# Batched cross-attention with layer norm: earlier projections, one norm on another engine, a store on a second queue

### What does this kernel compute?

```python
qs = (x @ wq).reshape(Bq, Lq, H, HD).transpose(0, 2, 1, 3)       # x, c: 32 x 256 x 256, H = HD = 16
ks_ = (c @ wk).reshape(Bq, Lk, H, HD).transpose(0, 2, 1, 3)
vs = (c @ wv).reshape(Bq, Lk, H, HD).transpose(0, 2, 1, 3)
scores = einsum('bhqd,bhkd->bhqk', qs, ks_) / sqrt(HD)
scores = where(mask[:, None, :, :], -inf, scores)                # true = key left out
attn = einsum('bhqk,bhkd->bhqd', softmax(scores), vs)
out = attn.transpose(0, 2, 1, 3).reshape(Bq, Lq, H * HD) @ wo + x
return (out - mean(out)) / sqrt(var(out) + 1e-5) * gamma + beta
```

### What was edited?

The two halves of the second query projection go into `p_w`, one ahead of the first max pass and one behind it. The first value projection goes ahead of the first turn, and with it its copies ahead of the first exponentials. The key projection of the second piece stays whole, and half of the third query projection follows it. The fourth query projection and the first output projection move one unit forward, and the second value projection goes from unit 2 to unit 4. The norm of batch 1 goes from GpSimd and ScalarE to VectorE, which does it just ahead of the residual of batch 2; GpSimd still makes its `rstd`. ScalarE issues the last store, and SyncE orders the others anew. The load of `xT1` goes ahead of that of `m_look`. In the run-time test of the mask, the turned minimum goes to `sc` instead of `p_w`. `query_bank(b)` replaces `p_p` wherever the query projections are written or read. The waits of the way with several blocks change accordingly and are left out here.

```diff
-        def key_bank(n, p):
-            return p_p if (n, p) == (0, PIECES - 1) else p_w
-
-        def value_bank(n, p):
-            return p_w if (n, p) == (0, 0) else p_p
-
+        def query_bank(b):
+            return p_w if b == 1 else p_p
 ...
-        K_AT, V_AT = 0, 2
-        Q_AT = {1: 2, 3: 3}
-        OUT_AT = {4: 0, 5: 1}
-        NORMAL_AT = {5: 0, 6: 1}
+        K_AT, V_AT = 0, 4
+        Q_AT = {1: 2, 2: 3}
+        OUT_AT = {3: 0, 5: 1}
+        NORMAL_AT = {5: 0}
+        MASK_AT = {3: 3}
         AHEAD_AT = UNITS - 2
+        BY_POOL = (0, 2)
 ...
+            load_xT(1)
             sp.dma_start(m_look[:, :], mask_t[1:GROUPS].rearrange("g c r -> (g c r)")
                          .rearrange("(p f) -> p f", p=P)).then_inc(s_look_in, 16)
-            load_xT(1)
 ...
-                for b in range(LAST):
-                    sp.wait_ge(s_y_early, b + 1)
-                    sp.dma_start(o_v[b], y[b][:, :, :]).then_inc(s_stored, 16)
-                for t in range(QT):
-                    sp.wait_ge(s_y, t + 1)
-                    sp.dma_start(o_v[LAST, :, t, :], y[LAST][:, t, :]).then_inc(s_stored, 16)
+                sp.wait_ge(s_y_early, 1)
+                sp.dma_start(o_v[0], y[0][:, :, :]).then_inc(s_stored, 16)
+                sp.wait_ge(s_y, QT)
+                sp.dma_start(o_v[1], y[1][:, :, :]).then_inc(s_stored, 16)
+                sp.wait_ge(s_y, QT + 1)
+                sp.dma_start(o_v[LAST, :, 0, :], y[LAST][:, 0, :]).then_inc(s_stored, 16)
+                sp.wait_ge(s_y_early, 2)
+                sp.dma_start(o_v[2], y[2][:, :, :]).then_inc(s_stored, 16)
 ...
-                    if b != LAST:
+                    if b in BY_POOL:
 ...
-                    if b != LAST:
+                    if b in BY_POOL:
                         pool.tensor_tensor(shift[b][:, :], neg_mean[b][:, :], rstd[b][:, :], ALU.mult).then_inc(s_shift, 1)
-                        pool.wait_ge(s_shift, b + 1)
+                        pool.wait_ge(s_shift, BY_POOL.index(b) + 1)
 ...
-                for b in range(LAST):
-                    power(b)
-                    times_gamma(b)
-                    if b == LAST - 1:
-                        power(LAST)
-                    plus_beta(b)
+                power(0)
+                times_gamma(0)
+                plus_beta(0)
+                power(1)
+                power(2)
+                times_gamma(2)
+                power(LAST)
+                plus_beta(2)
 ...
+            round_q(1, range(2))
             copy_max(0)
-            round_q(1, [1])
+            copy_v(1, 0, 0)
             exps(0)
 ...
-                        mask_rows(3, range(2))
+                    if u in MASK_AT:
+                        mask_rows(MASK_AT[u], range(2))
 ...
-                    copy_v(blocks, 0, 0, [0])
                     copy_max(1)
-                    copy_v(blocks, 0, 0, [1])
 ...
                 normalise(LAST - 1)
+                act.wait_ge(s_y, 2 * QT)
+                act.dma_start(out.rearrange("b (p t) d -> b p t d", t=QT)[LAST, :, 1, :],
+                              y[LAST][:, 1, :]).then_inc(s_stored, 16)
 ...
-            dve.tensor_reduce(least_all[:, :], p_w[0:1, 0:P], AX.X, ALU.min).then_inc(s_look, 1)
+            dve.tensor_reduce(least_all[:, :], sc[0:1, PG - 1, 0:P], AX.X, ALU.min).then_inc(s_look, 1)
             dve.wait_ge(s_look, 2)
             dve.tensor_scalar(one_block[:, :], least_all[:, :], TRUE_PAIR, None, ALU.is_ge).then_inc(s_one_block, 1)
-            round_q(1, 0)
             copy_q(1)
             own_max(1)
 ...
+                def scale(b, t):
+                    dve.wait_ge(s_centred, (QT if b == LAST else 0) + t + 1)
+                    dve.wait_ge(s_rstd, b + 1)
+                    dve.scalar_tensor_tensor(y[b][:, t, :], z_of(b, t), rstd[b][:, t:t + 1], beta_sb[:, :],
                                              ALU.mult, ALU.add).then_inc(s_y, 1)
+
+                def finish(b):
+                    for t in range(QT):
+                        centre(b, t)
+                    for t in range(QT):
+                        scale(b, t)
 ...
                         if u == UNITS - 1:
+                            finish(1)
                             residual(LAST - 1)
 ...
-                for t in range(QT):
-                    centre(t)
-                for t in range(QT):
-                    scale(t)
+                finish(LAST)
 ...
                 i = count(blocks, n, p)
                 pe.wait_ge(s_ctx[n][p], 16)
                 pe.wait_ge(s_wv, 16)
                 if i == 1:
-                    pe.wait_ge(s_look, 2)
+                    pe.wait_ge(s_q_full[0], 1)
                 elif (n, p) == (0, PIECES - 1):
-                    pe.wait_ge(s_q_full[2], 1)
+                    pe.wait_ge(s_z, 1)
                 else:
-                    pe.wait_ge(s_q_full[1], 1)
 ...
+                    last = pe.matmul(p_p[:, 0:D], cT[:, n, p, t, :], wv_sb[:, t, :], start=(t == 0), stop=(t == DT - 1))
                 last.then_inc(s_v_proj, 1)
-            def project_q(b, blocks):
 ...
                 if b == 1:
-                    pe.wait_ge(s_q_full[0], 1)
+                    pe.wait_ge(s_kT, 1)
                 elif b == 2:
-                    pe.wait_ge(s_kT, len(projected(blocks)))
+                    pe.wait_ge(s_v_copied, len(projected(blocks)) - 1)
                 elif b == 3:
-                    pe.wait_ge(s_v_copied, len(projected(blocks)))
+                    pe.wait_ge(s_q_full[2], 1)
 ...
             project_q(0, 1)
+            project_q(1, 1, [0])
             max_first(0)
-            project_q(1, 1)
+            project_q(1, 1, [1])
             pe.wait_ge(s_const, N_MAIN)
-            pe.wait_ge(s_kT, 1)
             pe.wait_ge(s_look, 1)
-            pe.transpose(p_w[0:1, 0:P], least_row[:, :], ident[:, :]).then_inc(s_look_turned, 1)
+            pe.transpose(sc[0:1, PG - 1, 0:P], least_row[:, :], ident[:, :]).then_inc(s_look_turned, 1)
+            project_v(1, 0, 0)
             turn_max(0, 0)
+            pe.wait_ge(s_look, 2)
             scores(0, 0, 1)
+            pe.wait_ge(s_max_rows, 1)
             max_first(1)
-            project_v(1, 0, 0)
 ...
                         elif u:
                             pe.wait_ge(s_rough, u)
+                        else:
+                            pe.wait_ge(s_kT, len(projected(blocks)))
 ...
-                        pe.wait_ge(s_z, b)
+                        pe.wait_ge(s_v_copied, len(projected(blocks)))
 ...
-                    if u == K_AT:
-                        project_k(blocks, 0, 1)
                     if u == V_AT:
                         project_v(blocks, 0, 1)
                     if u in Q_AT:
-                        project_q(Q_AT[u], blocks)
+                        project_q(Q_AT[u], blocks, [1] if blocks == 1 and Q_AT[u] == 2 else range(NG))
 ...
-                    project_k(blocks, 0, 1, [0])
+                    project_k(blocks, 0, 1)
                     turn_max(1, 1)
-                    project_k(blocks, 0, 1, [1])
+                    project_q(2, blocks, [0])
```

More of the change, by code:

```diff
@@ L356, in power @@
                     pool.wait_ge(s_rstd, b + 1)
-                    if b != LAST:
+                    if b in BY_POOL:
                         pool.tensor_tensor(shift[b][:, :], neg_mean[b][:, :], rstd[b][:, :], ALU.mult).then_inc(s_shift, 1)
-                        pool.wait_ge(s_shift, b + 1)
+                        pool.wait_ge(s_shift, BY_POOL.index(b) + 1)
                 def times_gamma(b):
                     pool.wait_ge(s_affine, 32)
-                    pool.wait_ge(s_normal, QT * (b + 1))
+                    pool.wait_ge(s_normal, QT * (BY_POOL.index(b) + 1))
                     pool.tensor_tensor(y[b][:, :, :], y[b][:, :, :],
                                        gamma_sb[:, :].unsqueeze(1).to_broadcast([P, QT, D]), ALU.mult).then_inc(s_scaled, 1)
-                    pool.wait_ge(s_scaled, b + 1)
+                    pool.wait_ge(s_scaled, BY_POOL.index(b) + 1)
                 def plus_beta(b):
@@ L370, in plus_beta @@
                                        beta_sb[:, :].unsqueeze(1).to_broadcast([P, QT, D]), ALU.add).then_inc(s_y_early, 1)
-                    pool.wait_ge(s_y_early, b + 1)
+                    pool.wait_ge(s_y_early, BY_POOL.index(b) + 1)
                 for n in range(1, blocks):
@@ L431, in copy_k @@
                 act.activation(kT[(i - 1) % 2][:, :, :, :],
-                               key_bank(n, p)[:, 0:NG * PB * BK].rearrange("p (g b c) -> p g b c", g=NG, b=PB),
+                               p_w[:, 0:NG * PB * BK].rearrange("p (g b c) -> p g b c", g=NG, b=PB),
                                ACT.Copy).then_inc(s_kT, 1)
@@ L439, in round_q, with copy_v @@
                     r = HALF[half]
-                    act.activation(q_mask[half][r, b, :, :], p_p[r, :].rearrange("p (g s) -> p g s", g=NG),
```

(72 more changed lines are left out.)

### What did one profiled run look like?

One profiled execution on the slowest core, in us unless ns is written; L12 is line 12 of the kernel. 1 busy time (PEld: TensorE's weight loads), 2 busy tenths in 40 slices (PEclk: granted clock), 3 DMA queues, 4 the chain that ended last, 5 costly groups with the idle time before them and its releaser, 6 DMA issues.

```text
span 61.0 us, 1294 instructions; the slowest of 8 cores (59.6 to 61.0 us)
## 1 busy us (share of the span) xinstructions
PE 49.7 (81%) x445; PEld 36.0 (59%) x445; DVE 38.2 (63%) x80; ACT 31.7 (52%) x62; POOL 31.7 (52%) x46
## 2 busy tenths in 40 slices
PE   2999999599999999999999999999999189900000
PEld 2787985586967587567677686786565056400000
DVE  4890047986985268669069369969974649591400
ACT  5910060826765947889977903909902963510000
POOL 4200039999939989986000000081985498378600
PEclk9999999999999999999999999999999999995555
DMA  0796999997986993000000000000004001300072
GB/s 0 184 226 126 291 283 277 228 230 167 338 240 92 37 58 28 0 0 0 11 0 0 5 0 5 0 11 0 0 0 172 0 5 63 120 5 0 16 257 87
DMA packets 3978, 5.43 MB, mean 89 GB/s; under 512 B 768, under 2 KB 2048, under 8 KB 3968
## 3 DMA queue, kind: packets, MB, share of 16 engines
q1 hardware_dynamic: 3968, 5.31, 37.0%
HBM read 4.26 MB, written 1.05 MB: 87 GB/s over the span
## 4 chain that ended last, share of the span: by engine, by line
PE 57%; POOL 21%; issue 7%; DVE 4%; ACT 3%; ACTq 1%; POOLq 0%; DVEq 0%
PE p_p L768 12%; PE mx L719 10%; PE mx L785 7%; PE p_w L868 7%; POOL y L369 6%; POOL y L364 6%; PE sc L808 5%; POOL rstd L354 5%; PE mx L794 3%; ACT y L496 3%; PE p_p L883 3%; PE p_w L736 2%; PE sc L811 2%; POOL var_eps L352 2%; PE p_p L736 1%
## 5 line engine op out<-in xcount | busy, mean ns | idle before, releaser
L294 POOL TENSOR_TENSOR k_hi<-kT,head_rows 64x512 fp32r<-64x512 f32 x7 | 7.7, 1093 | 6.8 <-ACT kT L431 6.4
L591 DVE TENSOR_REDUCE neg_max<-mx 128x16 f32<-128x1024 f32 x8 | 9.8, 1223 | 2.0 <-PE mx L785 2.0
L466 ACT ACTIVATE probs<-sc 128x1024 f32<-128x1024 f32 x8 | 8.2, 1021 | 4.0 <-PE sc L814 3.9
L768 PE MATMUL p_p<-xT,wq_sb 128*128 128x256 f32 x32 | 7.7, 382 | 0.0
L719 PE MATMUL mx<-neg_max 128*128 128x256 f32 x16 | 6.5, 581 | 1.2 <-DVE neg_max L548 1.2
L637 DVE TENSOR_TENSOR miss<-p_w,guess 128x256 f32<-128x256 f32 x7 | 3.0, 425 | 7.1 <-ACT guess L491 7.0
L785 PE MATMUL mx<-k_hi,q_mask 128*128 128x256 f32 x32 | 6.2, 314 | 0.8 <-DVE q_mask L574 0.8
L351 POOL TENSOR_SCALAR neg_mean<-moments 128x2 f32<-128x2 f32 x3 | 0.8, 262 | 11.3 <-DVE moments L660 11.1
L768 PEld LDWEIGHTS p_p<-xT,wq_sb 128*128 128x128 f32 x32 | 5.8, 190 | 0.8
L496 ACT ACTIVATE y<-z,shift,rstd 128x256 f32<-128x256 f32 x6 | 3.3, 593 | 5.6 <-POOL shift L358 5.6
L785 PEld LDWEIGHTS mx<-k_hi,q_mask 128*128 128x128 f32 x32 | 4.5, 188 | 2.2 <-DVE q_mask L574 1.2
(11 more groups left out here) (95 smaller groups left out, 93.1 us busy)
## 6 DMA issues: line engine op xcount, KB each, us to landing
xT<-x_t SPq DMA_DIRECT2D x4, 256.0 KB, 5.6
x_in<-x SPq DMA_DIRECT2D x4, 256.0 KB, 7.5
out<-y SPq DMA_DIRECT2D x3, 256.0 KB, 2.1
cT<-ctx_t SPq DMA_DIRECT2D x2, 128.0 KB, 3.4
wk_sb<-wk SPq DMA_DIRECT2D x1, 256.0 KB, 2.7
wq_sb<-wq SPq DMA_DIRECT2D x1, 256.0 KB, 5.5
wv_sb<-wv SPq DMA_DIRECT2D x1, 256.0 KB, 4.7
wo_sb<-wo SPq DMA_DIRECT2D x1, 256.0 KB, 4.3
```

Of the source, the lines that this page charges most:

```text
L294: return pool.tensor_tensor(to, keys[r, :, b % PB, :].unsqueeze(2).to_broadcast([r.stop - r.start, NG, HH, BK]), head_rows[r, :].unsqueeze ...
L466: act.activation(probs[n % 2][:, :, :], sc[:, :, 0:S], ACT.Exp, scale=SCALE).then_inc(s_exp, 1)
L591: dve.tensor_reduce(neg_max[n % 2][:, :, :, 0], mx[:, :, :].rearrange("p t (h c) -> p t h c", c=BK), AX.X, ALU.max, negate=True).then_inc( ...
L768: last = pe.matmul(p_p[:, g * S:(g + 1) * S], wq_sb[:, t, g * P:(g + 1) * P], xT[b][:, t, :], start=(t == 0), stop=(t == DT - 1))
```

### How fast was the old version?

| what | value |
|---|---|
| time, median of 3 runs | 63.22 us (62.69 to 64.22) |
| profiled execution, its own time | 62.83 us |
| its span, slowest core | 61.0 us (cores 59.6 to 61.0) |
| busy, share of span | TensorE 81%, VectorE 63%, ScalarE 52%, GpSimd 52% |
| mean granted TensorE clock of that core | 0.952 |

### Faster or slower?

Run time went down by 3.1%.

The changed kernel takes 60.75 us (median of 4 runs, 60.43 to 61.24) beside 62.95 us for the kernel before on the same chip. The ratio is 0.969, with a 95% interval of 0.963 to 0.975: faster by 3.1%, or about 1.95 us. The profiled execution has a span of 58.9 us on its slowest core (57.9 to 58.9), where it was 61.0 (59.6 to 61.0).

The account below looks back on a forecast made before the run. TensorE was taken to bound the kernel up to 36 us, GpSimd's serial norms to delay the end. Units 0.5 us and end 2.6 us gave 3.1 of 61.0 us; from the 63.22 us median, 60.1 us, range 59.2 to 61.4.

Parts of the forecast that it names:

- The units come 0.5 us earlier: Opening and units: half the second query projection (0.86 us) fills TensorE's 0.79 us gap before the first max pass; 0.5 us stays.
- ScalarE's stall of 2.58 us goes with the norm of batch 1, and the quotients come 0.66 us sooner: Last units: ScalarE no longer waits for GpSimd's shift of batch 1; quotients begin at 48.95 instead of 49.61 us.
- VectorE's four passes: Last units: about 0.43 us each ahead of the residual of batch 2, which starts near 47.2 instead of 46.60 us.
- That the norm's move is what ends the stall: Last units: with batch 1's norm on VectorE instead of GpSimd, ScalarE's 2.58 us wait before the last exponentials goes.
- The stall is on the path: Last units: ScalarE's 2.58 us wait delays the last exponentials to 47.86 us; TensorE then waits 1.44, VectorE 1.31 us.
- GpSimd free, the last rstd right behind the moments, the last addition at 55.9 us: End: last rstd, held until 55.10 us, follows moments near 53.4; last scale near 55.4, batch 2's addition near 55.9.
- The three last stores, on two queues, end the span 2.6 us earlier: End: the last two stores, issued from 57.86 to 59.0 us behind batch 2's, go on two queues; end 2.6 us earlier.

### Why the forecast held in direction, and the step of it that failed

The main cause of the measured gain of 3.1% (1.95 us): GpSimd's chain of norms ended last in the kernel before, 21% of the chain of waits, and the change starts it sooner and makes it shorter. It brings the last addition 2.69 us forward, counted from the first max pass; 0.64 of that are the units. Two edits share the rest, and each alone already does part of it: with only the norm of batch 1 on VectorE the kernel was 1.8% faster (ratio 0.982), with only the projections moved 2.2% (0.978), with both and the last store on ScalarE 3.1% (0.969). That GpSimd's row is what counts, a third kernel shows: the kernel before with batch 1 normalised behind the last exponentials loses ScalarE's stall, gives GpSimd batch 1 later, and is 2.8% slower (1.028).

- *The units come 0.5 us earlier.* Right. From the first max pass to the last scores it is 32.31 us instead of 32.95. The half of the second query projection that goes ahead of the first max pass did wait for its input, 0.94 us on core 1, as the forecast had feared, and that neither cost nor gained: the max pass behind it began at 10.9 us in the median of the cores, as before. What the other moves within the units bring one by one was not tried.
- *ScalarE's stall of 2.58 us goes with the norm of batch 1, and the quotients come 0.66 us sooner.* The stall went, and the quotients came 1.24 us sooner behind the last scores (4.10 instead of 5.34). VectorE's four passes cost less than was summed: before, VectorE had waited 1.22 us for the output projection just there, and the four passes, one in 0.4 us, mostly fill that wait. The residual moved by 0.15 us against the last scores, where 0.6 was expected.
- *That the norm's move is what ends the stall.* Incomplete. It does end it: with that move alone the last exponentials began 1.15 us behind the last scores, where it had been 3.59. But the prediction gave nothing to the output projection of batch 0, one unit earlier, which shortens the stall by itself. With the projections alone the wait for the shift of batch 1 fell from 2.58 to 1.49 us; when that output projection went back to its old unit (and the second value projection took its place), the wait was 2.65 us again and the ratio rose from 0.978 to 0.989. ScalarE normalised batch 0 sooner, so GpSimd was free when batch 1 came.
- *The stall is on the path.* Only together with GpSimd's row. With batch 1 merely normalised behind the last exponentials, the stall went as well, the quotients came 1.1 us sooner, and the last addition ended 1.54 us later.
- *GpSimd free, the last rstd right behind the moments, the last addition at 55.9 us.* The addition came sooner, as forecast, and by more: it ended at 54.57 us, and counted from the first max pass it gained 2.69 us, where the sum had 1.55 plus the 0.5 of the units. But the way there was another. The last rstd was still held by GpSimd's multiplication for batch 2, until 52.22 us, 0.43 us behind the moments (it had been 1.03 us). What moved it is GpSimd's row: it began batch 2 at 47.75 us instead of 50.82, with no batch 1 ahead of it.
- *The three last stores, on two queues, end the span 2.6 us earlier.* This is the step that failed. It took for granted that the stretch from the last addition to the end shrinks from 3.55 to about 2.5 us. It grew, from 3.32 to 4.06 us in the median of the cores. With all stores from SyncE it was 3.98 us (ratio 0.975), with the store of batch 2 put first 3.67 (0.971). So the second queue is not the cause, and the order accounts for about half at most (0.39 of the 0.74 us). The rest stays open. The candidate that is left is loads of program code: two or three overlap the last stores on every core of the four kernels with batch 1 on VectorE (3.7 to 4.1 us), and of the 32 cores of the four others only on three, those with the longest stretches (3.65 to 3.73 us). No run took them away.

The two errors, of about 0.6 us too little ahead of the last addition and about 1.8 us too much behind it, left the forecast of 3.1 us above the measured 1.95 us. 60.1 us was forecast with a range of 59.2 to 61.4, and 60.75 was measured. That the time came nearer than the gain is in part luck: the two errors have opposite signs, and the forecast was taken off 63.22 us, 0.5 us above the 62.69 us that the gain is counted from.

### What carries over to other kernels?

Where an engine works through a row of tasks off the main stream (here norms on GpSimd, with passes of 1.27 us), look for its place in the chain that ended last before counting a stall elsewhere: taking the stall away alone made this kernel slower. A producer moved one unit earlier can do as much for such a row as moving a task to another engine, and the two gains do not add up: to the last addition they were 1.72 us (with all the moves of projections) and 1.58 us alone, and 2.69 us together. Price the last stores by themselves, from the last arithmetic to the end of the span, and don't assume that a second issuing engine shortens that stretch.

### What did the runs show of the hardware?

- A product or an addition of 128x512 fp32 took 1.27 us on GpSimd, and an addition of the same size on VectorE 0.68 us (with one operand in PSUM). The Trainium skill, page "GPSIMD Engine Reference", section "4.1 Engine selection", puts operations with two inputs at about twice VectorE's time; 1.27 over 0.68 is 1.9, and the trace agrees.
- The issue of a store on SyncE took 0.33 to 0.68 us as a rule, but 0.7 to 2.0 us for one of the last three on 28 of the 32 cores of the four kernels with the norm of batch 1 on VectorE, and 0.94 to 1.08 us on 3 of the 32 cores of the four others, the three on which a code load ran into the last stores.
- The profile counts loads of program code of 8 and 16 KB, 0.3 to 1.7 us each, in the same DMA engines as the data. Their place against the last stores was another with the norm of batch 1 on VectorE; the moved projections alone, though they made the kernel 2.2% faster, left it as it was.
